# Attention phase: head sums normalised channel by channel through DRAM, with query, key and input work moved to GpSimd

## The chip, the cores and the metric

The kernel runs on one core of a Trainium2 chip. The metric is the device time of one execution in microseconds (us), the median of three runs. The trace is that of one further execution.

## The reference, cut to what matters

For 32 batches of 512 tokens with 256 channels: a layer norm, then causal attention with 16 heads of 16 channels, and a mixture of experts; both are added to the input.

```python
xn = _layernorm(x, axis=-1)
# attention
att = jnp.einsum('bhqd,bhkd->bhqk', q, k) * (1.0 / math.sqrt(D)) + bias[None]   # causal, with slopes
att = jax.nn.softmax(att, axis=-1)
y = jnp.einsum('bhqk,bhkd->bhqd', att, v)
attention = y.transpose(0, 2, 1, 3).reshape(B, T, C) @ w_proj.T
# experts: softmax router, the two best of 8 experts with a capacity, relu(buf @ W1 + b1) @ W2 + b2
x = x + attention + experts
```

## The kernel before, in words

The program has three phases one behind the other: attention, routing, experts. Only attention is changed.

Attention is a software pipeline. One turn works on one batch i, and there are 32 turns; turns 1 to 29 are one hardware loop. A turn has 24 points k = 0 to 23: eight pairs of heads, and for each pair three units r = k mod 3. Three pairs of PSUM banks, `units`, are shared by the scores and the maxima. At each point, every engine runs its own hand-written list, and semaphores join the lists:

- TensorE (PE): waits until VectorE has done the maxima of point k-2, then `scores` (L890, L895) of pair k//3 into one bank pair; waits until ScalarE has done the exponentials of point k-1, then `score_maxima` (L874) of the pair four ahead; then the point's piece, if it has one. Pieces are: queries and keys of the next batch (`qk`, L781, points 1, 3, 5, 7), its values (L781, points 9, 11), the sums of probabilities times values (`weighted_sums`, L909, of head group g at points 8, 14, 20 and at 2 of the next turn, the second part two points later), the turn of a group's sums to token-major (`turn_y`, L919, four transposes in float32, points 12, 18, 0, 6), the transposes of the normalised sums (L796, y_hl, points 13, 15), the projection of the batch before (L781, wp, points 17, 19), the transposes of the batch after next (L796, xhl, points 21, 23). Every even group also has a small transpose `turn_c` (L881, points 2, 8, 14, 20).
- VectorE (DVE): at each point `maximum` (L566), which reads the maxima's scores with a mask: two instructions of 384 and two of 128 columns at r = 0, two of 256 at r = 1, two of 512 at r = 2. Around it: `negate` (L577, L580), `low_qk` (L553), `normalise` (L588 reciprocal, L590 product) of each group, the layer norm's statistics (L507 to L525), `scale_x` (L534), copies of transposes from PSUM (`keep_xt` L541, `keep_yt` L598), `add_input` (L607), maxima of expert weights (L647).
- ScalarE (ACT): the exponentials (L732) of each point, and ahead of them copies out of PSUM (`keep_xt` L692, `keep_yt` L697, `high_qk` L705, `keep_v` L712, `keep_c` L721, `keep_y` L739).
- GpSimd (POOL): `place_v` (L483), the split of x and y into two float16 parts (L465/L467, L474/L476), the root of the layer norm (L448 to L455).
- SyncE (SP) issues all DMAs of this phase on one queue, in a written order: queries and keys go to DRAM and come back stacked, `rows_c` (L375) puts each group's maxima into rows of `q_st`, four transfers a group, before the scores of that group may start.

Here "c(k)" is the `turn_c` matmul of point k, and S(k), M(k) are the first scores and maxima matmuls of point k.

## Time and profile before

| | us |
|---|---|
| median of 3 runs | 2746.03 (2743.14 to 2746.72) |
| profiled execution, its own time | 2747.28 |
| its span in the trace | 2745.4 |
| attention phase in the trace | 0 to about 1552 |
| one turn of the loop | 45.42 |

Busy time of the whole span: PE 87%, DVE 73%, ACT 60%, POOL 22%. The attention phase alone is much fuller on DVE than the experts' phase. In the rows below, a window row gives for each engine its busy us and (x) the number of instructions, then the granted TensorE clock as a share of full speed (1.00 is 2.4 GHz, 0.50 is 1.2 GHz), the mean busy share of the DMA engines and GB/s. A timeline row is: start, duration, engine, line, operation, output<-input, shape, count, and in brackets how long the engine sat idle before it and what released it.

### The profile page before, as it was taken

What the parts mean: (1) busy time and instruction counts of PE and PEld (TensorE: products, weight loads), DVE (VectorE), ACT (ScalarE), POOL (GpSimd) and SP (SyncE); (2) the same over time, 40 slices, a digit from 0 to 9 for tenths busy, and PEclk for the clock granted to TensorE, in tenths of its full rate; (3) what the DMA queues carried; (4) which work ended last, traced back from release to release, by engine and by line L of the source; (5) the groups of instructions that cost most, each with busy time, mean ns of one, the idle gap of its engine ahead of it and who ended that gap; (6) DMA issues with size and microseconds to landing.
All of it is one profiled execution on the core that took longest, in us unless ns stands there. A gap on an engine that the chain in (4) does not pass through costs nothing. (4 is left out here: it accounts for less than half of the span.)

```text
span 2745.4 us, 78482 instructions
## 1 busy us (share of the span) xinstructions
PE 2395.1 (87%) x27012; PEld 1500.4 (55%) x27012; DVE 1997.3 (73%) x6471; ACT 1652.0 (60%) x2455; POOL 611.4 (22%) x935
## 2 busy tenths in 40 slices
PE   2699999999999999999999409999989998999991
PEld 1344444444444444444444206777767776777771
DVE  2899999999999999999999494445545554555542
ACT  1466666666666666666666435666656665666660
POOL 2022222221212121222221000031313232222224
PEclk9899999999999999999999659999999999999996
DMA  2243434343343434343433352233433433343434
GB/s 89 84 143 113 141 117 137 123 131 128 125 135 119 140 114 140 114 140 114 142 114 110 125 174 74 63 113 113 127 112 114 126 119 115 110 131 116 122 98 140
DMA packets 261655, 329.73 MB, mean 120 GB/s; under 512 B 36154, under 2 KB 217962, under 8 KB 261354
## 3 DMA queue, kind: packets, MB, share of 16 engines
q1 hardware_dynamic: 249204, 293.96, 33.0%
q0 software_dynamic: 12288, 33.57, 4.1%
q8 instruction: 106, 1.74, 0.3%
q14 instruction: 57, 0.47, 0.1%
HBM read 204.67 MB, written 121.63 MB: 119 GB/s over the span
## 5 line engine op out<-in xcount | busy, mean ns | idle before, releaser
L566 DVE CUSTOM_DVE_ANT_0 units<-units,mask_q 128x384 f32<-128x384 f32 (+3 forms) x2048 | 949.6, 517 | 44.4 <-PE units L874 38.6
L732 ACT ACTIVATE probs<-units,scales 128x1024 f32<-128x1024 f32 (+1 forms) x768 | 742.1, 968 | 275.0 <-PE units L895 272.7
L1557 PE MATMUL ps_h<-xb,w1s 128*128 128x320 f16 x3072 | 502.9, 300 | 1.1 <-DVE xb L1444 0.7
L1419 ACT ACTIVATE relu<-ps_h,b1s,scales 128x320 f32<-128x320 f32 x512 | 315.9, 617 | 311.0 <-PE ps_h L1557 306.3
L1379 POOL DMA_INDIRECT yg<-y_scratch,rows_q x256 | 271.7, 1061 | 900.7 <-DMA y_scratch<-yo 483.5
L1461 DVE TENSOR_TENSOR hs<-relu,hs 128x640 f16<-128x640 f32 x256 | 209.2, 823 | 307.4 <-ACT hs L1419 307.4
L1570 PE MATMUL ps_o<-w2s,hs 128*128 128x256 f16 x3072 | 419.4, 273 | 7.6 <-DVE yo L1471 7.6
L1557 PEld LDWEIGHTS ps_h<-xb,w1s 128*128 128x128 f16 x3072 | 295.5, 98 | 103.4 <-ACT hs L1419 1.1
L1570 PEld LDWEIGHTS ps_o<-w2s,hs 128*128 128x128 f16 x3072 | 298.9, 98 | 74.1 <-DVE yo L1471 10.3
L909 PE MATMUL ps_y<-probs,v_ones 128*32 128x512 f32 (+3 forms) x4096 | 332.6, 443 | 6.2 <-DVE y_nrm L590 6.2
L1419 ACT ACTIVATE hs<-ps_h,b1s,scales 128x320 f16<-128x320 f32 x512 | 311.6, 609 | 0.0
L890 PE MATMUL units<-q_st,k_st 53*128 53x512 f16 (+3 forms) x2048 | 296.4, 305 | 7.0 <-DMA q_st<-c_rows 4.1
L874 PE MATMUL units<-k_st,q_st 51*128 51x384 f16 (+3 forms) x2048 | 270.1, 301 | 34.4 <-ACT probs L732 20.0
L566 DVE DVE_READ_ACCUMULATOR2_ANT maxima<- 128x1 f32 x2048 | 286.9, 140 | 0.0
L895 PE MATMUL units<-maskT 64*128 64x64 bf16 (+1 forms) x4096 | 229.7, 202 | 0.0
L781 PE MATMUL ps_m<-xT,wa 128*128 128x512 f16 x768 | 193.9, 390 | 32.6 <-DVE xT L541 26.0
L1540 PE MATMUL ps_x<-place,xg 128*128 128x320 f16 x1024 | 164.8, 305 | 62.7 <-DMA xg<-xhl_scratch 48.3
L895 PEld LDWEIGHTS units<-maskT 64*128 64x128 bf16 x4096 | 190.0, 96 | 50.8 <-issue 1.3
L1483 DVE SCALAR_TENSOR_TENSOR spare<-yg,weight,spare 128x256 f32<-128x256 f32 x256 | 106.9, 479 | 145.9 <-DMA spare<-acc_scratch 111.8
L890 PEld LDWEIGHTS units<-q_st,k_st 53*128 53x128 f16 x2048 | 98.5, 93 | 189.0 <-issue 143.3
L909 PEld LDWEIGHTS ps_y<-probs,v_ones 128*32 128x32 f32 x4096 | 110.3, 109 | 158.0 <-issue 128.1
L705 ACT ACTIVATE qk_rows<-ps_m,scales 128x512 f16<-128x512 f32 x128 | 88.0, 687 | 123.8 <-PE ps_m L781 123.3
(140 smaller groups left out, 2629.6 us busy)
## 6 DMA issues: line engine op xcount, KB each, us to landing
qk_scratch<-qk_rows SPq DMA_DIRECT2D x128, 256.0 KB, 2.3
xg<-xhl_scratch SPq DMA_DIRECT2D x64, 512.0 KB, 3.9
q_st<-qk_scratch SPq DMA_DIRECT2D x256, 96.0 KB, 2.2
k_st<-qk_scratch SPq DMA_DIRECT2D x256, 96.0 KB, 2.2
xin<-x SPq DMA_DIRECT2D x32, 512.0 KB, 4.1
xhl_scratch<-xhl SPq DMA_DIRECT2D x32, 512.0 KB, 2.6
qk_scratch<-qk_rows SPq DMA_DIRECT2D x128, 128.0 KB, 2.0
w_share<-w SPq DMA_DIRECT2D x64, 256.0 KB, 5.0
```

Of the source, the lines that this page charges most:

```text
L566: last = dve.tensor_tensor_reduce(out=tile, in0=tile, in1=mask_q[:, T - n:T], scale=1.0, scalar=-3e38, op0=ALU.add, op1=ALU.max, accum_out ...
L732: act.activation(probs[:, g % 2, 2 * jj:2 * jj + 2, r * T:r * T + size], units[:, S_SLOT[r], :, 0:size], ACT.Exp, scale=sc(S_INV)).then_in ...
L781: last = pe.matmul(out, left(l, c), right(r, c), start=(n == 0), stop=(n == len(terms) - 1), skip_group_check=True)
L874: last = pe.matmul(units[:, M_SLOT[r], s, at:at + n], q_st[rows, pr, qt * P:n], k_st[rows, pr, 0:n], start=True, stop=True, skip_group_che ...
L890: pe.matmul(units[:, S_SLOT[r], s, at:at + size], k_st[rows, pr, kt * P:(kt + 1) * P], q_st[rows, pr, kt * P:T], start=True, stop=False, s ...
L895: last = pe.matmul(units[:, S_SLOT[r], s, at:at + n], maskT[rows, 1, half], maskT[rows, 0, half, 0:n], start=False, stop=(half == 1), skip ...
L909: last = pe.matmul(ps_y[32 * j:32 * j + 32, kt * P:T], v_ones[:, kt, g * HPG + j, :], probs[:, g % 2, j, P_OFF[kt]:P_OFF[kt] + T - kt * P] ...
L1379: pool.indirect_dma_start(yg[:, k, j], None, y_dram[odd], bass.IndirectOffsetOnAxis(ap=rows_q[:, k, bb, j:j + 1], axis=0)).then_inc(yg_lan ...
L1419: last = act.activation(dst, ps_h[:, k % H_BANKS, 0:GS], ACT.Relu, bias=b1s[:, e, m:m + 1], scale=sc(UP_SC))
L1461: dve.tensor_tensor(hs[:, half, 1, at:at + 2], relu[:, at:at + 2], hs[:, half, 0, at:at + 2], ALU.subtract).then_inc(h_lo, 1)
L1557: last = pe.matmul(ps_h[:, k % H_BANKS, 0:GS], w1s[:, l, c, e, at:at + P], xb[:, r, c, e].rearrange("p b s -> p (b s)"), start=(n == 0), s ...
L1570: last = pe.matmul(ps_o[:, t, 0:C], hs[:, half, l, k, lo:hi], w2s[:, r, half * MH + k, e], start=(half == 0 and k == 0 and n == 0), stop=( ...
```

## The change

The sums stay channel-major. ScalarE copies each group's sums out of PSUM into one of two buffers; SP stores them to DRAM (`y_raw`), reads back the 16 heads' row of sums as 128 x 64, and the values as channels x tokens. VectorE takes one reciprocal of 128 x 64 a turn; SP stores it and reads it back repeated over each head's 16 channels; VectorE then normalises all channels with one instruction of 128 x 1024, and GpSimd splits the result right into `yT`. `turn_y`, the transposes of y and both `keep_yt` are gone. ScalarE keeps queries and keys whole (`qk32`), and GpSimd makes both float16 parts; GpSimd also runs `scale_x`. `rows_c` has two transfers a group in place of four. The pieces of the turn and SP's list are rearranged.

```diff
-        Y_TURNED_AT = (13, 15)
-        PROJECT_AT = (17, 19)
-        X_TURNED_AT = (21, 23)
+        X_TURNED_AT = (15, 17)
+        PROJECT_AT = (19, 21)
+        STATISTICS_AT = (3, 4, 5, 6)
+        RECIPROCALS_AT, NORMALISE_AT = 10, 15
 # SP
+                def store_y(b, g):
+                    sp.wait_ge(y_kept, 4 * b + g + 1)
+                    sp.dma_start(y_raw[b, g], y_sums[:, g % 2]).then_inc(y_stored[g % 2], 16)
+                def load_y(b):
+                    for n in range(2):
+                        sp.wait_ge(y_stored[n], 32 * (b + 1))
+                    ...
+                    sp.dma_start(sums[:], parts[1, 0].rearrange("h (e t) -> h e t", e=P // NH)).then_inc(sums_in, 16)
+                    ...
+                    for c in range(NC):
+                        ...
+                        sp.dma_start(y_cols[:, c], values).then_inc(y_in, 16)
+                def store_rec(b):
+                    sp.wait_ge(y_rec_made, b + 1)
+                    sp.dma_start(rec_dram[b]..., y_rec[:]).then_inc(rec_stored, 16)
+                def load_rec(b):
+                    sp.wait_ge(rec_stored, 16 * (b + 1))
+                    ...
+                    for c in range(NC):
+                        heads = rec_dram[b, HALF * c:HALF * c + HALF].rearrange("(h o) t -> h o t", o=1)
+                        sp.dma_start(y_recs[:, c], heads.to_broadcast([HALF, HD, T])).then_inc(recs_in, 16)
 # GpSimd
+                def split_qk(b, n):
+                    ...
+                    pool.tensor_copy(qk_rows[:, h, qk, 0, :], qk32[:, n % 2]).then_inc(qk_hi, 1)
+                    ...
+                    pool.tensor_tensor(qk_rows[:, h, qk, 1, :], qk32[:, n % 2], qk_rows[:, h, qk, 0, :], ALU.subtract
+                                       ).then_inc(qk_lo, 1)
-                    pool.tensor_copy(y_hl[:, 0], y_nrm[:]).then_inc(y_split, 1)
+                    pool.tensor_copy(yT[:, 0], y_cols[:]).then_inc(y_split, 1)
 # VectorE
+                def reciprocals(b):
+                    dve.wait_ge(sums_in, 16 * (b + 1))
+                    ...
+                    dve.reciprocal(y_rec[:], sums[:]).then_inc(y_rec_made, 1)
+                def normalise(b):
+                    dve.wait_ge(y_in, 16 * NC * (b + 1))
+                    dve.wait_ge(recs_in, 16 * NC * (b + 1))
+                    dve.scalar_tensor_tensor(y_cols[:], y_cols[:], sc(Y_SC), y_recs[:], ALU.mult, ALU.mult).then_inc(y_normed, 1)
+                        if k - 1 == X_TURNED_AT[1]:
+                            keep_xt(i + 2)
 # TensorE
-                        pe.wait_ge(yt_hi, b + 1)
-                        pe.wait_ge(yt_lo, b + 1)
+                        if norm:
+                            pe.wait_ge(xt_lo, b + 4)
+                        ...
+                        pe.wait_ge(y_split, 2 * b + 2)
-                            pe.wait_ge(y_normed, 4 * b + g)
+                            pe.wait_ge(y_kept, 4 * b + g)
```

On PE, from the piece of point 17 to the piece of point 19, before: the first projection, point 18 with `turn_y` (L919), point 19 with the second projection.

```order
L781 MATMUL ps_m<-wp,yT 128x256 x12
...
L890 MATMUL units<-q_st,k_st 128x512 x2
...
L874 MATMUL units<-k_st,q_st 128x384 x2
L874 MATMUL units<-k_st,q_st 128x128 x2
L919 MATMUL ps_y<-ident,y_sums 128x128 x4
...
L890 MATMUL units<-q_st,k_st 128x384 x2
...
L874 MATMUL units<-k_st,q_st 128x256 x2
L781 MATMUL ps_m<-wp,yT 128x256 x12
```

The same stretch now:

```order
L836 MATMUL ps_m<-ident,xhl 128x128 x8
...
L922 MATMUL units<-q_st,k_st 128x512 x2
...
L906 MATMUL units<-k_st,q_st 128x384 x2
L906 MATMUL units<-k_st,q_st 128x128 x2
...
L922 MATMUL units<-q_st,k_st 128x384 x2
...
L906 MATMUL units<-k_st,q_st 128x256 x2
...
L821 MATMUL ps_m<-wp,yT 128x256 x12
```

Point 17 now ends with the second part of x's transposes, point 18 has no piece, and the first projection stands at point 19. It writes the bank `ps_m` that the transposes filled, so it waits for `keep_xt` on DVE.

On DVE, from `negate` of point 17 to the maxima of point 19, now:

```order
L650 SCALAR_TENSOR_TENSOR c_hl<-maxima,c_hl 128x2x8
L629 REGISTER_ALU
L636 ISA units,maxima<-units,mask_q 128x384
L636 ISA maxima 128x1
L636 ISA units,maxima<-units,mask_q 128x384
L636 ISA maxima 128x1
L636 ISA units,maxima<-units,mask_q 128x128
...
L616 ISA
L617 COPY xT<-ps_m 128x1024
L629 REGISTER_ALU
L636 ISA units,maxima<-units,mask_q 128x256
```

The copy `keep_xt`, which stood ahead of the maxima of point 0, stands behind the maxima of point 18. Before, behind `negate` of point 17 stood the last `scale_x` and `add_input` of the first projection:

```order
L580 SCALAR_TENSOR_TENSOR c_hl<-maxima,c_hl 128x2x8
L534 TENSOR_SCALAR xs<-xin,mv,rstd 128x256
...
L607 SCALAR_TENSOR_TENSOR acc<-ps_m,scales,x_res 128x512
L559 REGISTER_ALU
L566 ISA units,maxima<-units,mask_q 128x384
```

On SP, from `rows_c` of group 2 to `rows_c` of group 3, now:

```order
L378 DMA q_st<-c_rows 2x8x128 x2
L403 ISA
L403 DMA rec_scratch<-y_rec 128x64
...
L383 DMA y_raw<-y_sums 128x512
...
L412 DMA y_recs<-rec_scratch 128x1x512
...
L356 DMA qk_scratch<-qk_rows 128x512
...
L370 DMA q_st<-qk_scratch 48x2x512
...
L378 DMA q_st<-c_rows 2x8x128 x2
```

Before, between the two sets of rows stood only the stores of the second keys and their four stacking loads. Each transfer of rows was `1x8x128 x4` and is `2x8x128 x2`. Now the store of the reciprocals, a store of sums and the two loads of the reciprocals stand between, each behind its wait.

## Rows read from the trace of the kernel before

**Rows 1.** Windows: one turn cut at c(14), c(20), c(2); and turn 29.

```profile
706.83:718.03 11.20, 10.53 (x133) 6.05 (x134) 10.68 (x42) 6.96 (x9) 2.69 (x6) 1.00 0.18 59
718.03:729.16 11.13, 9.68 (x124) 4.83 (x124) 10.74 (x42) 7.16 (x9) 1.22 (x1) 1.00 0.38 123
729.16:752.25 23.09, 22.19 (x269) 11.46 (x269) 21.79 (x89) 16.57 (x23) 6.63 (x16) 1.00 0.49 163
1406.30:1451.70 45.40, 42.38 (x526) 22.32 (x524) 43.19 (x172) 30.69 (x40) 10.53 (x21) 1.00 0.38 128
```

**Rows 2.** Groups of instructions by form, attention phase: busy us, mean ns | idle.

```profile
L553 DVE SCALAR_TENSOR_TENSOR qk_rows<-ps_m,scales,qk_rows 128x512 f16<-128x512 f32 x128 | 95.3, 744 | 24.2 <-ACT qk_rows L705 24.1
...
L919 PE MATMUL ps_y<-ident,y_sums 128*128 128x128 f32 x512 | 83.9, 286 | 1.9 <-ACT y_sums L739 1.9
```

**Rows 3.** Timeline of PE, points 6, 7 and 12.

```profile
739.25 0.28 PE L874 MATMUL units<-k_st,q_st 51*128 51x256 f16 x2
...
749.07 0.39 PE L890 MATMUL units<-q_st,k_st 53*128 53x512 f16 x2
```

**Rows 4.** Timeline of ACT: the two exponentials of points 6 and 7.

```profile
738.09 2.25 ACT L732 ACTIVATE probs<-units,scales 128x1024 f32<-128x1024 f32 x2
```

**Rows 5.** Timeline of PE: sums, a projection, S(21), M(21) and M(23).

```profile
707.51 1.71 PE L909 MATMUL ps_y<-probs,v_ones 128*32 128x512 f32 x16
...
712.65 1.47 PE L781 MATMUL ps_m<-wp,yT 128*128 128x256 f16 x12
...
720.35 0.39 PE L890 MATMUL units<-q_st,k_st 53*128 53x512 f16 x2
...
720.66 0.38 PE L874 MATMUL units<-k_st,q_st 51*128 51x384 f16 x4
...
723.95 0.39 PE L874 MATMUL units<-k_st,q_st 51*128 51x512 f16 x2 [0.54 <-ACT probs L732]
```

**Rows 6.** Timeline of DVE, from `add_input` to the maxima of point 0.

```profile
719.17 0.14 DVE L566 DVE_READ_ACCUMULATOR2_ANT maxima<- 128x1 f32 x1
...
721.20 0.57 DVE L566 CUSTOM_DVE_ANT_0 units<-units,mask_q 128x384 f32<-128x384 f32 x1
...
722.69 0.14 DVE L566 DVE_READ_ACCUMULATOR2_ANT maxima<- 128x1 f32 x1
...
724.61 0.69 DVE L566 CUSTOM_DVE_ANT_0 units<-units,mask_q 128x512 f32<-128x512 f32 x1
...
725.87 0.14 DVE L566 DVE_READ_ACCUMULATOR2_ANT maxima<- 128x1 f32 x1
...
726.76 0.69 DVE L541 COPY xT<-ps_m 128x1024 f16<-128x1024 f16 x1 [0.27 <-issue]
727.37 0.56 DVE L566 CUSTOM_DVE_ANT_0 units<-units,mask_q 128x384 f32<-128x384 f32 x1
```

**Rows 7.** Groups by form: those nearest to the added operations.

```profile
L467 POOL TENSOR_TENSOR xhl<-xs,xhl 128x1024 f16<-128x1024 f32 x32 | 68.2, 2130 | 2.6
...
L1110 DVE TENSOR_TENSOR t<-spare,one 128x1024 f32<-128x1024 f32 x1 | 1.2, 1224 | 0.0
```

**Rows 8.** DMA issues: count, KB each, median us to landing.

```profile
xin<-x SPq DMA_DIRECT2D x32, 512.0 KB, 4.1
...
acc_scratch<-acc SPq DMA_DIRECT2D x64, 256.0 KB, 2.1
```

**Rows 9.** Timeline of ACT and PE behind the last turn.

```profile
1536.96 0.60 ACT L739 ACTIVATE y_sums<-ps_y 128x512 f32<-128x512 f32 x1 [3.51 <-PE ps_y L909]
...
1544.47 2.72 PE L781 MATMUL ps_m<-wp,yT 128*128 128x256 f16 x12 [0.87 <-DVE yT L598]
```

**Rows 10.** Windows at the start of turn 31, columns as in rows 1.

```profile
1496.00:1498.00 2.00, 0.68 (x14) 0.39 (x14) 1.93 (x12) 1.22 (x2) 0.00 (x0) 1.00 0.64 195
1498.00:1500.00 2.00, 1.79 (x17) 0.68 (x21) 1.97 (x9) 0.83 (x2) 0.00 (x0) 0.68 1.02 378
```

**Rows 11.** Timeline of PE: the sums of point 2 in turn 31.

```profile
1499.01 3.21 PE L909 MATMUL ps_y<-probs,v_ones 128*32 128x512 f32 x16
```

More of the change, by code:

```diff
@@ L404, in turn @@
                         store_q(i + 1, 0)
-                    rows_c(i, 1)
+                    if not first:
+                        store_y(i - 1, 3)
                     if front:
                         store_k(i + 1, 0)
+                    if not first:
+                        load_y(i - 1)
+                    if front:
                         stack_qk(i + 1, 0)
@@ L410, in turn @@
                     rows_c(i, 2)
+                    if not first:
+                        store_rec(i - 1)
+                    store_y(i, 0)
+                    if not first:
+                        load_rec(i - 1)
                     if front:
@@ L457, in root, with scale_x @@
                     assert own.n == ROOT_STEPS
+                def scale_x(b):
+                    pool.wait_ge(root_made, ROOT_STEPS * (b + 1))
+                    apart(pool)
+                    for j in range(NT):
+                        last = pool.tensor_scalar(xs[:, j, :], xin[:, j, :], mv[:, j, 0:1], rstd[:, 2, j:j + 1],
+                                                  ALU.subtract, ALU.mult)
+                    last.then_inc(xs_made, 1)
+                def split_qk(b, n):
+                    h, qk = n // 2, n % 2
+                    if not first_batch(b):
+                        pool.wait_ge(qk_stored[h], 64 * b)
+                    pool.wait_ge(qk_kept, 4 * b + n + 1)
+                    apart(pool)
+                    pool.tensor_copy(qk_rows[:, h, qk, 0, :], qk32[:, n % 2]).then_inc(qk_hi, 1)
+                    pool.wait_ge(qk_hi, 4 * b + n + 1)
+                    apart(pool)
+                    pool.tensor_tensor(qk_rows[:, h, qk, 1, :], qk32[:, n % 2], qk_rows[:, h, qk, 0, :], ALU.subtract
+                                       ).then_inc(qk_lo, 1)
                 def split_x(b):
@@ L667, in _ @@
                     guess(b)
-                    if b == 1:
-                        keep_xt(0)
-                    for j in range(NT):
-                        scale_x(b, j)
-                for n in range(4):
-                    low_qk(0, n)
+                    keep_xt(b)
                 dve.wait_ge(r_ready, 1)
@@ L681, in _ @@
                 run_turns(dve, turn)
-                normalise(NB - 1, 2)
-                normalise(NB - 1, 3)
-                keep_yt(NB - 1)
+                reciprocals(NB - 1)
+                normalise(NB - 1)
                 add_input(NB - 1, 0)
@@ L913, in weighted_sums @@
                         last.then_inc(pv_ready, 1)
-                def turn_y(b, g):
-                    pe.wait_ge(y_kept, 4 * b + g + 1)
-                    for j in range(NT):
-                        last = pe.transpose(ps_y[:, j * P:(j + 1) * P], y_sums[:, j * P:(j + 1) * P], ident32[:])
-                    last.then_inc(y_turned, 1)
                 def piece(i, k, first, norm, front):
@@ L940, in piece @@
                             weighted_sums(b, g, (k - SUMS_AT[g]) // 2)
-                        over = SUMS_AT[g] + 4
-                        if over < POINTS and k == over and not (late and first):
-                            turn_y(b, g)
-                        if over >= POINTS and k == over - POINTS and not first:
-                            turn_y(i - 1, g)
                 def turn(i, first=False, norm=True, front=True):
@@ L968, in turn @@
                         piece(i, k, first, norm, front)
-                transpose_x(0, 0, False)
-                transpose_x(0, 1, False)
+                    if not first:
+                        pe.wait_ge(p_kept, 2 * i)
+                transpose_x(0, 0)
+                transpose_x(0, 1)
                 for n in range(4):
```

231 lines of the change are left out of this document (104 added, 127 removed).

## Prediction, made before the changed kernel ran

> **What bounds the kernel now.** I read the windows first, then the timeline of each engine through one turn. One turn of attention takes 11.20 + 11.13 + 23.09 = 45.42 us, and PE is busy for 42.4 us of it, DVE for 43.2, ACT for 30.7, POOL for 10.5; turn 29 reads the same as the turn in the middle that I cut in three [rows 1]. The reader should see that two engines are nearly full and neither is full: they hand work to each other at each of 24 points. So a us taken from either is worth less than a us, and what it is worth is read from the chain through the points. The chain has three links, all in the code: S(k) waits for the maxima of k-2 on DVE, M(k) waits for the exponential of k-1 on ACT, a piece waits for whoever empties `ps_m`.
>
> How quick the links are: M(21) starts at 720.66 and DVE starts on it at 721.20, 0.54 later; its four instructions end at 722.69, so 1.49 at r = 0; at r = 2 they last from 724.61 to 725.87, 1.26 [rows 5, 6]. From the end of a maximum to c(2) at 729.16 it is 0.3: maxima 0 start at 727.37, plus 1.49 is 728.86 [rows 1, 6]. S(21) to M(23) is 3.60 (720.35 to 723.95): the second of these points waits in M for ACT, which has an exponential, a copy of 1024 columns and one more exponential to do [rows 5].
>
> **What the change takes away and adds.** `turn_y`: 83.9 us over 128 sets, 0.66 each, four a turn [rows 2]. `low_qk`: 95.3 over 128, 0.74 each, four a turn [rows 2]. With the transposes of y, `scale_x`, `normalise` and `keep_yt`, PE loses 3.5 us a turn and DVE about 7, of which one product of 1024 columns (1.22 by the nearest row [rows 7]; between 1.2 and 1.3 with the scale) and a reciprocal of 64 columns (under that) give back 1.7. If work were all, the turn would fall to about 41 us. I walk the chain instead, in the three parts of rows 1.
>
> Part A, c(2) to c(14), 23.09 now. `turn_y` at point 6 lies in the shadow of the exponential: the two exponentials of points 6 and 7 run from 738.09 for 2.25 us, the first ends at about 739.20, and M(7) starts at 739.25 [rows 3, 4]. Without `turn_y`, M(7) starts at the same moment behind the queries and keys of point 5; the 0.6 us becomes idle time. Point 12 is the same. What is left is small: about 0.3 of waits for DVE ahead of point 12. From S(12) at 749.07 to c(14) at 752.25 it is 3.18 now, because DVE is behind [rows 1, 3]. With DVE free it is 0.31 (S to M) + 0.54 + 1.49 + 0.3 = 2.64. So part A wins 0.3 + 0.5 = 0.8 and is 22.3.
>
> Part B, c(14) to c(20), 11.20 now. To S(15) it is 2.32, as from c(20) at 718.03 to S(21) at 720.35 [rows 1, 5]. Points 15 to 17 get what points 21 to 23 have now, both transposes of x and the sums between, so S(15) to M(17) is 3.60. Then the new order bites. The first projection at point 19 writes `ps_m`, so it waits for `keep_xt`, and DVE has that copy behind the maxima of point 18: 0.54 + 1.26 (maxima 17) + 0.47 (`negate`: 725.87 to about 726.34) + 1.49 (maxima 18) + 0.69 (the copy [rows 6]) + 0.15 (handover, my estimate) = 4.60. Then the projection, about 1.40 of its 1.47 [rows 5]. Sum: 2.32 + 3.60 + 4.60 + 1.40 = 11.92, 0.7 longer than now, though three pieces left. PE has only points 18 and 19 without piece to do in those 4.6 us.
>
> Part C, c(20) to c(2), 11.13 now. To DVE's start on maxima 21: 2.32 + 0.31 + 0.54 = 3.17. From there to the end of maxima 23, 721.20 to 725.87 is 4.67 now [rows 6], and an `add_input` comes into it, 0.66 (0.75 less what overlaps the next). Then `negate` and a small maximum 0.7 (now 1.50 until 727.37, with the copy in it), 1.49 and 0.3. Sum 3.17 + 4.67 + 0.66 + 0.7 + 1.49 + 0.3 = 10.99, 0.1 less.
>
> The turn: 22.3 + 11.9 + 11.0 = 45.2, against 45.42. Over 29 turns that is 6 us. I give each part 0.3 us of error, so 44.5 to 46 a turn.
>
> **What hides the rest.** GpSimd: four splits of half of 1.04 + 2.13, that is 1.6 each, and `scale_x`, between 1 and 4 us for 1024 columns by its copy and its two-tensor product [rows 7]; its sum is 20 to 23 us in 45, and x's parts are due at points 15 and 17, some 3 us after they are made. If that cover is gone, the transposes stall PE. The y path: reciprocal at point 10, a store of 32 KB of about 2 us (the 256 KB store lands in 2.1 [rows 8]), two loads of together 512 KB in 4.1 by the row of the same size, 0.5 of issue each: 8 us against the 8.5 from point 10 to point 15. `rows_c` of group 3 stands behind them in the queue and, by the same sums, lands when point 18 wants it, with nothing to spare. Halving the transfers of rows takes 1.3 us of issue away and is worth nothing by itself.
>
> The ends: the y path behind the last turn has nothing to hide it. Now it is 7.5 us from `keep_y` to the first projection (1536.96 to 1544.47 [rows 9]). Then: 0.6, store 2.6, load 2.6, reciprocal 0.6, store 2.5, loads 4.6, product 1.25, split 3.2, together 17; less 1 for the `turn_y` ahead of the last sums: 8 more. Turns 0, 30 and 31, which have fewer pieces, win some 5. Net 3 lost.
>
> **The clock.** At the start of turn 31 PE has 0.68 us of work in one window of 2 us; the granted clock then falls from 1.00 (2.4 GHz) through 0.68 to its half, 1.2 GHz [rows 10]. The 16 matmuls of sums that start there take 3.21 us; the same take 1.71 at full clock [rows 5, 11]. A fall costs 1.5 us where PE is the one waited for. In the loop of before this never happens: turn 29 reads 1.00. But the loop has no gap like the one of part B. After the change PE does only points 18 and 19 in the 4.6 us before the projection, twice 0.31 + 0.31 us. S(19) waits for maxima 17 until 0.54 + 1.26 + 0.3 = 2.1 us in, point 19 takes 0.6, and the remaining 1.9 us are one gap. That is as thin as turn 31's. And what follows, projection, sums, projection, is what DVE's maxima 21 wait for. So I expect a fall in most turns, 1.5 us less a little: +1.3 a turn net of the 0.2 won.
>
> **Forecast.** 29 x 1.3 = 38, plus 3, on 2745.4 of span: 2786; the profiled execution stands 1.3 us above the median (2747.28 against 2746.03), so the same figure serves for the median within its error. One fall a turn: 2770 to 2805; a second fall at points 0 and 1 (S(1) waits for maxima 23, some 1.1 us behind the 0.6 of point 0) in every other turn: up to 2830.
>
> **Rivals.**
> 1. No falls. The gap is then harmless: 45.2 a turn, 2743, from 2725 to 2765 with the error of the parts. For it: a gap of 1.9 us is shorter than those of turn 31's start taken together. Against: the thin stretch is as long.
> 2. Faster. The place is part B: if the projection did not wait for maxima 18 (because DVE gets to them at once, PE's M(17) coming earlier than ACT allows by my sum), it would start up to 1.9 us sooner, and DVE's freed 5 us would carry through part C. 43.5 a turn: 2746 - 29 x 1.9 + 3 = 2694. It decides the sign from 0.3 us a turn on, with no falls. For it: PE and DVE both have less to do. Against: every term of the 4.60 is a row.
> 3. Late transfers. The reciprocals' way round through DRAM ends behind point 15, or `rows_c` 3 behind point 18, by 1 to 2 us of 45: 2775 to 2805 without any fall, up to 2840 with. The DMA engines are busy for 0.38 of a turn [rows 1], and the change adds 2.1 MB (four stores, two loads of values and two of reciprocals, 256 KB each). The Trainium skill, page "DMA: Bandwidth & Descriptors", section "Why a DMA increments its semaphore by 16 and not by 1", says that a transfer is spread over the largest number of engines up to 16 that divides the slowest dimension of both sides. The repeated load has 8 heads there, so by it only 8 engines work and the load would take longer than a plain one of its size; no row of this trace has such a load.
> 4. GpSimd and VectorE in each other's way. GpSimd's two-tensor product of 1024 columns takes 2.13 us [rows 7]; DVE works nearly without pause in this phase, mostly on PSUM. The new product on DVE reads SBUF twice. If it waited for a split of GpSimd, that is 2.1 us more at point 15, of which maxima 15 pass on about 1.5: 2746 + 29 x 1.5 = 2790. The Trainium skill, page "SBUF — State Buffer", section "SBUF: two separate sides", states such an exclusive lock between GpSimd and a VectorE instruction with two SBUF inputs for the whole instruction; no row of this trace has the two side by side. By my sum GpSimd is idle when the product runs, so this chance is counted into rival 3's.
>
> **Chances.** Falls in most turns 0.45; no falls and about the same 0.22 (of this half is faster than 0.2%, or 5 us, which is about what a measurement of this kernel can tell); faster as in rival 2, 0.17; late transfers 0.16. Range 2712 to 2830: it leaves out the better part of rival 2 and the worst of rivals 1 and 3 together. The likeliest case's own range is 2770 to 2805. Faster 0.28, same 0.10, slower 0.62.
>
> **What would show it.** In the trace after: turns of 46.5 to 47 us; a wait of about 1.9 us of the first wp matmul for DVE xT; granted clock below 1.00 in the windows of each turn, and sums that last 2 to 3 us behind it; PE idle at points 6, 7, 12, 13 for ACT. Windows at 1.00 throughout with turns of 45 would make rival 1 true. A wait of the product for DMA y_recs, or of scores for c_rows, would make rival 3 true. I am wrong if the wait at point 19 is short.

## The result, and the profile after

The changed kernel takes 2875.24 us (median of 4, 2873.51 to 2876.02) against 2746.38 for the kernel before (2743.14 to 2748.45): a ratio of 1.0471, interval 1.0459 to 1.0484. It is slower, as forecast, but by 129 us and not by 40. The profiled execution has a span of 2871.7 us against 2745.4.

The copies of c into `c_rows` on ScalarE mark points 2, 8, 14 and 20 in every turn, so their starts cut the trace into the parts of the prediction. From c(14) of turn 1 to c(14) of turn 30 it is 162.30 to 1478.84 us before and 164.97 to 1588.48 after: 29 turns of 45.40 and of 49.09, 107 us more. The head is 2.7 us later. From c(14) of turn 30 to the last sum with the input it is 91.7 us instead of 72.8, 18.9 more. What comes behind the attention takes back 2.

One turn of after, cut as in [rows 1] by PE's transposes of c, and in the fourth row part B of the turn before. Columns: stretch, length, busy time of PE, PEld, DVE, ACT, POOL, granted clock, DMA share, GB/s:

```profile
703.16:717.84 14.68, 10.48 (x126) 5.72 (x126) 12.24 (x40) 7.44 (x10) 7.98 (x6) 0.88 0.45 146
717.84:729.27 11.43, 9.43 (x117) 4.49 (x116) 9.87 (x36) 6.90 (x9) 0.00 (x0) 1.00 0.33 105
729.27:751.56 22.29, 20.19 (x252) 10.17 (x253) 18.64 (x82) 15.46 (x22) 14.38 (x28) 1.00 0.66 205
652.93:668.97 16.04, 11.97 (x126) 6.35 (x126) 12.23 (x40) 7.43 (x10) 7.98 (x6) 0.72 0.41 139
```

Part A (c(2) to c(14)) has the length forecast, 22.29, and part C (c(20) to c(2)) is 0.4 above its forecast in this turn. The loss is part B: 14.7 us in some turns, 16.0 in others, against 11.20 before. As means of 28 turns the three parts are 22.29, 15.02 and 11.70, where they were 23.09, 11.20 and 11.11. What happens in part B stands in three timelines. First GpSimd and VectorE around point 15 (start, length, operation, idle time before it):

```profile
701.19 3.62 POOL L515 TENSOR_SCALAR xs<-xin,mv,rstd 128x256 f32<-128x256 f32 x3
705.05 1.04 POOL L537 CAST xhl<-xs 128x1024 f16<-128x1024 f32 x1 [0.24 <-POOL xs L515]
706.17 2.13 POOL L539 TENSOR_TENSOR xhl<-xs,xhl 128x1024 f16<-128x1024 f32 x1
```

```profile
706.20 3.18 DVE L663 SCALAR_TENSOR_TENSOR y_cols<-y_cols,scales,y_recs 128x1024 f32<-128x1024 f32 x1 [0.74 <-issue]
709.30 0.55 DVE L636 CUSTOM_DVE_ANT_0 units<-units,mask_q 128x384 f32<-128x384 f32 x1
```

`scale_x` takes GpSimd four times 1.21 us, 4.84 in all, and comes behind the last step of the root and the last split of keys. A turn later, whole:

```profile
746.06 0.20 POOL L507 TENSOR_TENSOR rstd<-rstd 128x4 f32<-128x4 f32 x1
746.47 0.61 POOL L525 CAST qk_rows<-qk 128x512 f16<-128x512 f32 x1 [0.21 <-DMA qk_scratch<-qk_rows]
747.23 1.16 POOL L528 TENSOR_TENSOR qk_rows<-qk,qk_rows 128x512 f16<-128x512 f32 x1
748.37 4.84 POOL L515 TENSOR_SCALAR xs<-xin,mv,rstd 128x256 f32<-128x256 f32 x4
```

So the split of x meets the product of y. The product lasts 3.18 us and ends 1.08 behind the end of GpSimd's subtraction (708.30). It is held: in the loop it starts behind the subtraction in 19 of 28 turns, and in each of them it ends 1.08 behind the subtraction's end, whenever it started; in the other nine it starts first, and the lengths are exchanged. One such turn, GpSimd and then VectorE:

```profile
1050.76 3.14 POOL L539 TENSOR_TENSOR xhl<-xs,xhl 128x1024 f16<-128x1024 f32 x1
```

```profile
1050.62 1.28 DVE L663 SCALAR_TENSOR_TENSOR y_cols<-y_cols,scales,y_recs 128x1024 f32<-128x1024 f32 x1 [0.56 <-issue]
```

Then PE in the same turn as the first pair:

```profile
707.38 0.86 PE L941 MATMUL ps_y<-probs,v_ones 128*32 128x256 f32 x16
710.99 0.28 PE L922 MATMUL units<-q_st,k_st 53*128 53x256 f16 x2 [2.75 <-DVE maxima L636]
...
711.79 1.04 PE L836 MATMUL ps_m<-ident,xhl 128*128 128x128 f16 x8
...
716.42 1.48 PE L821 MATMUL ps_m<-wp,yT 128*128 128x256 f16 x12 [1.40 <-DVE xT L617]
```

The maxima of point 15 stand behind the product, and S(17) waits 2.75 us for them (the expectations call this the wait at point 16, whose work it follows). The clock falls (windows of 1 us from 710.73: 0.71, 0.50, 0.50, 0.58, then 1.00), the eight transposes take 1.04 instead of 0.62, and then comes the forecast wait for `keep_xt`. In the turns of 16.0, nine of the 28, the wait at S(17) is the same, but the clock stays low through the projection, which takes 2.74 instead of 1.48; in the one of the fourth row it is at 0.50 from 660.5 until 669.5.

The turns in which the product starts first are hardly shorter (13.8 to 14.7, eight of the nine at least 14.3). There S(17) waits only 0.5 to 0.7 us, but GpSimd's split of y comes earlier, and in eight of the nine its subtraction (1054.96 to 1057.09 in the turn below) meets the small `negate` of point 17. VectorE and then PE, in the turn of the exchanged lengths:

```profile
1055.79 1.33 DVE L647 TENSOR_SCALAR c_hl<-maxima 128x16 f16<-128x16 f32 x1
```

```profile
1059.67 2.74 PE L821 MATMUL ps_m<-wp,yT 128*128 128x256 f16 x12 [3.12 <-DVE xT L617]
```

The negation takes 0.17 us elsewhere. Behind it the maxima of point 18 and `keep_xt` come late, the projection waits 3.12 us in one piece, and the clock falls there.

The drain, behind the last exponential, SP's issues first, then VectorE, then PE; it answers to [rows 9]:

```profile
1657.38 0.34 SPq L403 DMA_DIRECT2D rec_scratch<-y_rec  x1
1663.78 1.27 SPq L412 DMA_DIRECT2D y_recs<-rec_scratch  x2
```

```profile
1669.48 1.28 DVE L663 SCALAR_TENSOR_TENSOR y_cols<-y_cols,scales,y_recs 128x1024 f32<-128x1024 f32 x1 [12.13 <-DMA y_recs<-rec_scratch]
```

```profile
1674.27 2.72 PE L821 MATMUL ps_m<-wp,yT 128*128 128x256 f16 x12 [22.49 <-POOL yT L548]
```

### The profile page after: what moved, and what is told of

It is laid out like the page before. It is cut to its first block and busy times, and to the rows that moved or that the text cites. A ratio compares the mean times of both kernels' runs of the same rounds, so it can differ in the third digit from the quotient of the medians.

```text
span 2871.7 us, 77362 instructions
## 1 busy us (share of the span) xinstructions
PE 2345.0 (82%) x25988; PEld 1442.4 (50%) x25988; DVE 1897.5 (66%) x5991; ACT 1622.7 (57%) x2423; POOL 997.3 (35%) x1319
## 3 DMA queue, kind: packets, MB, share of 16 engines
q8 instruction: 105, 1.72, 0.3%
## 5 line engine op out<-in xcount | busy, mean ns | idle before, releaser
L775 ACT ACTIVATE probs<-units,scales 128x1024 f32<-128x1024 f32 (+1 forms) x768 | 734.6, 967 | 343.6 <-PE units L927 341.5
L922 PE MATMUL units<-q_st,k_st 53*128 53x512 f16 (+3 forms) x2048 | 310.1, 318 | 113.7 <-DVE maxima L636 108.9
L906 PE MATMUL units<-k_st,q_st 51*128 51x384 f16 (+3 forms) x2048 | 284.3, 316 | 62.2 <-ACT probs L775 51.0
L525 POOL CAST qk_rows<-qk 128x512 f16<-128x512 f32 x128 | 78.2, 611 | 690.2 <-ACT qk L749 645.2
L927 PE MATMUL units<-maskT 64*128 64x64 bf16 (+1 forms) x4096 | 239.6, 208 | 0.0
L927 PEld LDWEIGHTS units<-maskT 64*128 64x128 bf16 x4096 | 197.3, 99 | 58.2 <-issue 11.2
```

The costliest lines, as they stand in the source:

```text
L775: act.activation(probs[:, g % 2, 2 * jj:2 * jj + 2, r * T:r * T + size], units[:, S_SLOT[r], :, 0:size], ACT.Exp, scale=sc(S_INV)).then_in ...
L906: last = pe.matmul(units[:, M_SLOT[r], s, at:at + n], q_st[rows, pr, qt * P:n], k_st[rows, pr, 0:n], start=True, stop=True, skip_group_che ...
L922: pe.matmul(units[:, S_SLOT[r], s, at:at + size], k_st[rows, pr, kt * P:(kt + 1) * P], q_st[rows, pr, kt * P:T], start=True, stop=False, s ...
L927: last = pe.matmul(units[:, S_SLOT[r], s, at:at + n], maskT[rows, 1, half], maskT[rows, 0, half, 0:n], start=False, stop=(half == 1), skip ...
```

## Experiments

The theory after reading this, with three parts. Hold: a GpSimd instruction on SBUF keeps certain VectorE instructions waiting. Order: the projection waits for `keep_xt`, which stands behind the maxima of point 18. Clock: a gap on PE makes the granted clock fall, and what follows pays. The rivals: VectorE is simply full (work), or the product waits for its reciprocals (DMA). "Turn" below is the mean of 28 turns in the profile; after has 49.11, before 45.42.

| run | us | ratio to before, interval | turn |
|---|---|---|---|
| e1_norm17 | 2901.57 | 1.0574 (1.0554 to 1.0593) | 50.01 |
| e2_early | 2822.91 | 1.0279 (1.0253 to 1.0306) | 47.41 |
| e3_scale | 2836.89 | 1.0341 (1.0320 to 1.0363) | 48.08 |
| e4_both | 2786.76 | 1.0155 (1.0135 to 1.0174) | 46.26 |
| e5_scale11 | 2813.34 | 1.0247 (1.0225 to 1.0269) | 47.32 |
| e6_amax | 2791.02 | 1.0175 (1.0156 to 1.0193) | 46.45 |
| e7_fill | 2840.81 | 1.0354 (1.0333 to 1.0375) | 47.98 |
| e8_rows4 | 2875.85 | 1.0481 (1.0457 to 1.0506) | 49.06 |
| e9_recs | 2860.32 | 1.0436 (1.0418 to 1.0453) | 48.86 |
| e10_scale10 | 2810.62 | 1.0249 (1.0232 to 1.0266) | 47.06 |
| e11_share | 2785.57 | 1.0157 (1.0139 to 1.0174) | 46.39 |
| e12_all | 2781.73 | 1.0143 (1.0126 to 1.0160) | 46.38 |
| e13_qk_alone | 2741.33 | 0.9993 (0.9980 to 1.0005) | 45.28 |
| e14_scale_alone | 2811.57 | 1.0254 (1.0236 to 1.0273) | 47.75 |
| e15_both_old_y | 2811.84 | 1.0255 (1.0237 to 1.0274) | 47.71 |
| e16_fill13 | 2728.57 | 0.9954 (0.9935 to 0.9972) | 44.77 |

**The hold and the place of the product.**

```
-        RECIPROCALS_AT, NORMALISE_AT = 10, 15
+        RECIPROCALS_AT, NORMALISE_AT = 10, 17
```

> The kernel after, with VectorE's product of y and the reciprocals moved from point 15 to point 17 and nothing else. Theory H (hold): in the kernel after the product takes 3.18 us where it starts beside GpSimd's subtraction of x (706.17 to 708.30) and 1.28 where it starts ahead of it, so GpSimd's two-tensor instruction holds VectorE up. At point 17 that subtraction has ended, so the product takes 1.28 in every turn and PE's wait of 2.75 us at point 16 falls under 0.7. But GpSimd's split of y now starts only after point 17, meets the negation or the copy of xT, and holds one of those for up to 2 us, so the time stays near that of after: 2860 to 2890 us, the loss in another place. Rival W (work alone, no hold): the product costs 1.28 wherever it stands and nothing is held; then the wait of the projection shrinks with PE's at 16 and the time falls by 29 x 1.9, to about 2820. Rival D (DMA): the product waits for the reciprocals to land (about 0.7 us idle before it); at point 17 this idle time is gone, 29 x 0.7 = 20 us faster, the product's length as before.

The product takes 1.28 us in every turn, and the hold moves to the negation behind it: 16 columns that take 0.17 us elsewhere take 1.95 beside GpSimd's subtraction of y (723.30 to 725.42). VectorE and then PE:

```profile
720.78 1.28 DVE L663 SCALAR_TENSOR_TENSOR y_cols<-y_cols,scales,y_recs 128x1024 f32<-128x1024 f32 x1
...
723.51 1.95 DVE L647 TENSOR_SCALAR c_hl<-maxima 128x16 f16<-128x16 f32 x1
```

```profile
728.01 2.74 PE L821 MATMUL ps_m<-wp,yT 128*128 128x256 f16 x12 [3.88 <-DVE xT L617]
```

So theory H is right about the place, and rival W (work alone) is out; so is rival D's gain of 20 us. The time, 2902, is above the 2860 to 2890 that I had written: the two waits of after have become one of 3.88 us, and the projection runs at half clock in every turn.

**The order, the scaling, and both.** Two edits and their sum:

```
                         evacuate(i, k, first, front)
+                        if norm and k - 1 == X_TURNED_AT[1]:
+                            keep_xt(i + 2)
                         if head:
                             maximum(*head, r)
```

```
+        SCALE_AT = (11, 11, 12, 12)
...
+                        for j in range(NT):
+                            if k == SCALE_AT[j]:
+                                scale_x(i + 2, j)
```

> The kernel after, with VectorE's copy of the low half of xT taken ahead of the maxima of point 18 instead of behind them. Theory O (order): the projection at point 19 waits for this copy, which has 1.49 us of maxima ahead of it; the wait of 1.40 us (in other turns 1.3 or 3.1) shrinks by up to 1.49, so 1.3 to 1.5 us a turn and 40 us in all, about 2835; where the gap falls under what makes the clock fall, another 1 to 1.5 us a turn, down to 2795. Theory H (the hold alone is the loss): the copy moves, but the wait of 2.75 us at point 16 stands and the clock still falls there, so no more than 1.4 a turn is won: 2835. Rival: no gain (within 5 us of 2875), because maxima 18 then come later and S(20) waits for them instead.

> The kernel after, with the scaling of x given back to VectorE (two of its four instructions behind the maxima of point 11, two behind those of point 12; 0.41 us each in the kernel before, 1.21 each on GpSimd in the kernel after). Theory H with late GpSimd: GpSimd's four take 4.84 us and push its split of x into the product at point 15; with them gone the split ends about 1.5 to 2.5 us earlier, the product takes 1.28 us without idle time before it, and PE's wait at point 16 falls from 2.75 to under 1 us: 2.0 to 2.7 won in most turns less 0.8 for the added work of VectorE, so about 29 x 1.5 = 45 less, 2830. Rival W: VectorE is simply full in this stretch; 1.64 us of work come back to it and the time rises to 2890 or more.

> Both edits together: scaling of x on VectorE at points 11 and 12, and the copy of xT ahead of the maxima of point 18. If the hold and the order are two separate losses, their gains add: 2875 - 45 - 40 = 2790, and if no gap is left that makes the clock fall, 1 to 1.5 us a turn more, down to 2750, near the kernel before. If they are one chain (VectorE's work between point 14 and the projection), the sum is less than the parts: about 2825.

e2 wins 1.7 us a turn: the projection starts without a wait, partly at half clock (1.99 us), while S(17) still waits 2.77 us. e3 wins 1.0: the product takes 2.37, and not the 1.28 expected, still beside the subtraction (684.32 to 686.44), because GpSimd's cast starts 0.7 us behind c(14) instead of 1.9, which is not early enough. e4 wins 2.85, the sum of the two (2.7). Order and hold are separate losses. In e4 part B is 11.57 us in the 12 of 28 turns at full clock, with the product still held, and 12.0 to 12.4 in the turns with a fall.

**Product freed, and the clock instead.**

```
-        SCALE_AT = (11, 11, 12, 12)
+        SCALE_AT = (11, 11, 11, 11)
```

> The run with both edits (scaling on VectorE at points 11 and 12, early copy of xT), but all four scaling instructions behind the maxima of point 11. In the run with both edits GpSimd's subtraction of x still ended at 856.92 and the product beside it lasted 2.33 us instead of 1.28. Here x is scaled some 0.8 us earlier at the same work. Theory H: the hold ends when the subtraction ends, so the product lasts about 1.3 to 1.6, S(16) comes 0.8 earlier, and the falls of the clock that were left in about every third turn go: 2760 to 2770. Rival (work alone sets it): same work, same time, 2787 within 5. Rival: the four in a row delay the maxima of point 12 and what is won at 15 is lost there: 2787 to 2795.

> The run above (all four at point 11), and VectorE's two reductions of the shares of the later weights (0.68 us each) moved from points 21 and 22 to points 8 and 10, where VectorE stood idle 0.44 and 0.69 us. In the stretch from c(20) to c(2) PE waits 0.30 + 1.00 + 0.65 us for maxima; so up to 1.3 us a turn off that stretch, less 0.25 where the first one comes too late: about 1.0 x 29 = 30 us below the run above, 2735, which would be under the kernel before (2744). Rival: ScalarE or the pieces bound that stretch right behind, and only 0.3 a turn is won: 2755.

In e5 the product is 1.28 us in every turn, and part B takes 10.68 us in the four turns at full clock, so what was left of the hold cost 0.9 a turn. Yet the kernel is 27 us slower than e4. Four scalings in a row (1.38 us) delay the maxima of point 12, c(14) waits 1.50 us for them close behind a wait of 0.76 for ScalarE, and the clock falls there in most turns. The same wait stands in e6. PE of e6 in one turn, and windows behind c(14) of the turn before it (columns as above):

```profile
804.18 0.28 PE L912 MATMUL units<-k_st,q_st 51*128 51x256 f16 x2 [0.76 <-ACT probs L781]
...
805.96 0.28 PE L919 MATMUL units<-ident,c_hl 128*32 128x128 f16 x1 [1.50 <-DVE maxima L637]
```

```profile
759.00:761.00 2.00, 2.00 (x16) 0.51 (x16) 1.27 (x5) 0.84 (x2) 1.30 (x1) 0.50 0.76 256
761.00:763.00 2.00, 2.00 (x14) 0.33 (x8) 1.40 (x3) 0.00 (x0) 0.48 (x1) 0.50 0.19 64
763.00:765.00 2.00, 2.00 (x20) 1.20 (x18) 0.87 (x3) 1.15 (x2) 1.92 (x2) 0.55 0.00 0
```

PE is busy throughout at 0.50, and VectorE has idle time (1.27, 1.40 and 0.87 us of work in windows of 2): the part is bound by a slow PE. The second rival of e5 had the place right; that the clock falls in the gap and makes the loss larger than the gain stood in none of the three.

e6 takes 22 us off e5, less than the 30 I had written; its places are points 8 and 10 for the two reductions. The stretch c(20) to c(2), by the copies of c, is 10.95 in every turn. In e5 it is 11.5 in the eight turns at full clock, but 12.0 to 12.5 in the other 20, for there is a second fall in it. PE of e5 at point 23, and the window behind it:

```profile
652.85 0.50 PE L928 MATMUL units<-q_st,k_st 53*128 53x384 f16 x2 [1.00 <-DVE maxima L637]
```

```profile
654.00:656.00 2.00, 2.00 (x5) 0.65 (x6) 2.00 (x11) 0.94 (x1) 0.00 (x0) 0.50 0.52 134
```

So the two reductions (0.68 us each) cost 0.55 a turn as work and 0.65 more through the clock, and e6 loses part of that again elsewhere.

**The clock by itself.** PE repeats products for the maxima into the same place, in the gaps:

```
-                            score_maxima(*head, r)
+                            score_maxima(*head, r, {16: 21, 19: 9}.get(k, 1))
```

> The kernel after, with PE's product for the maxima of point 16 written 21 times and that of point 19 9 times instead of once, the same values to the same place, to fill the gaps of 2.75 and 1.40 us ahead of S(17) and the projection with work that nobody waits for. Theory C (clock): the granted clock then stays at 1.00, the work at half clock from 711 to 714.5 (and to 670 in the longer turns) is done at full speed; the longer turns lose their 1.6 us and the others about 0.5, because there VectorE is behind: 29 x 1.2 = 35 less, about 2840. The product of y still takes 3.18. Rival: clock falls cost nothing because VectorE is the one waited for: 2875 within 5. Rival: the added work itself comes on the path: above 2880.

2840.81, as theory C had it. In the turn from 692 to 706 every window of 2 us reads 1.00, and the projection takes 1.48 behind a wait of 1.09. Useless work that PE does in a gap wins 34 us, with nothing else changed. In that kernel part B is at full clock in 27 of 28 turns: 14.24 us in the 21 where the product is held, 13.6 in six where it starts first. Against the 10.68 of e16 below, that is about what the hold, with the scaling on GpSimd, and the order cost without the clock.

**The rows, and the reciprocals.** e8 writes the rows of c in four transfers again:

> The kernel after with the rows of c written by four transfers of one row each instead of two of two rows. All theories: SP's queue issues 1.3 us more a group; PE's waits for c_rows in the kernel after sum to 1.7 us in all, so nothing moves: 2875 within 8. If the queue were the bound at points 12 or 18 (rival 3 of the prediction), it would be slower by 10 or more.

2875.85: no difference, the edit is worth nothing. It shows one thing more: SP issues the load of the reciprocals 0.6 us later against c(14), the product starts 0.8 later (medians), now behind the subtraction in every turn, and still nothing is lost. Idle time ahead of a product that will be held costs nothing. e9 makes the reciprocals at point 8 and moves their store and load forward in SP's queue:

```
+                    if not first:
+                        store_rec(i - 1)
                     rows_c(i, 2)
                     if not first:
-                        store_rec(i - 1)
+                        load_rec(i - 1)
                     store_y(i, 0)
-                    if not first:
-                        load_rec(i - 1)
```

> The kernel after, with the reciprocals at point 8 instead of 10 and, in SP's queue, their store ahead of the rows of group 2 and their load ahead of the store of y, group 0. Question: in the kernel after VectorE stands idle 0.4 to 1.4 us ahead of the product, and the product starts 4.2 to 5.0 us behind the last issue of y_recs. Theory D: it waits for that transfer. Then here, with the load issued about 1.5 us earlier, the idle time is gone, the product starts ahead of GpSimd's subtraction of x in nearly every turn and lasts 1.28 (GpSimd's then lasts about 3.2). What is won, 0.7 + 1.9 us, is only partly kept, because the split of y then meets the negation: 2845 to 2870. Theory H2: it is GpSimd's cast of x (ends at 706.09, product at 706.20) that holds the start; then the idle time stays, since the cast stays where it is, and so does the time: 2875 within 5.

Of the 28 products of the loop 21 take 1.28 to 1.77 us, and some start without idle time (948.98), inside GpSimd's cast. So it is not the cast that holds the start, and the idle time belongs to the transfer, as theory D says. It is not gone, though: 0.5 us in the median where it was 0.7, for the load is issued only 0.3 earlier against c(14), and not 1.5. Once started inside the cast (948.58 to 949.62), the product is still held by it: 1.72 instead of 1.28. The time is in the range written, and the gain is small because in 19 turns the negation of point 17 is now held (1.2 to 1.33).

**All mends together.** e10: scaling at points 10 and 11. e11: also the two reductions at points 1 and 2 of the next turn. e12: also the edit of e9.

> Early copy of xT, and the scaling on VectorE behind the maxima of points 10 and 11, two each. All four at point 11 made the product short (1.28 us in every turn) but left a wait of 1.50 us for VectorE at c(14) right behind 0.76 for ScalarE, and the clock fell to its half for the 4 us behind it. Theory C (the placing of the waits on PE decides through the clock): point 10 has 0.69 us of VectorE idle, so two instructions cost nothing there, the wait at c(14) is 0.5 to 0.85, the clock stays up in most turns and the product is short: 2750 to 2765. Rival: the scaling at point 10 meets GpSimd's subtraction of the keys (1.16 us, some 0.3 behind) and is held by it for up to 1.2 us: 2780 to 2800.

> The run above with the two reductions of the shares (0.68 us each) moved from points 21 and 22 to points 1 and 2 of the next turn, where VectorE is idle 0.29 and 0.86 us. Moved to points 8 and 10 they took 0.55 us off the stretch c(20) to c(2) (11.50 to 10.95) and cost it elsewhere. Here little is lost at the new place: 0.3 to 0.55 a turn, 9 to 16 us below the run above, 2740 to 2755. Rival: same as above within 5, if the stretch from c(2) on takes the 0.5 back.

> The run above with the reciprocals' edit too (point 8, store and load earlier in SP's queue). If the product already starts without idle time there, nothing changes: within 5 us of the run above. If VectorE is now so early at point 15 that it waits for the reciprocals by some tenths, up to 0.5 a turn is won: 2730 to 2750, and then below the kernel before.

e10: 2811, the rival's case, and above its 2780 to 2800. VectorE, and GpSimd's subtraction of the keys beside it:

```profile
667.50 1.62 DVE L611 TENSOR_SCALAR xs<-xin,mv,rstd 128x256 f32<-128x256 f32 x2
...
675.85 1.28 DVE L664 SCALAR_TENSOR_TENSOR y_cols<-y_cols,scales,y_recs 128x1024 f32<-128x1024 f32 x1 [0.35 <-issue]
```

```profile
667.82 1.16 POOL L521 TENSOR_TENSOR qk_rows<-qk,qk_rows 128x512 f16<-128x512 f32 x1
```

The first two scalings take 1.62 us instead of 0.73 (the second one 1.29 instead of 0.41, in every turn), and c(14) waits 1.53. e11 wins 25 us (expected: 9 to 16), because in e10 the stretch c(20) to c(2) holds a fall of the clock in 16 of 28 turns and in e11 in none: 11.94 us become 10.84. e12 is the same as e11: 4 us less, with intervals that overlap, and turns of 46.38 and 46.39. Its product started without idle time already. None of the three comes near the 2730 to 2765 that I had hoped for, as the clock still falls behind c(14).

**Parts of the change added alone to the kernel before**, and the filled gap. e13 is `split_qk` with its buffer `qk32`; e14 is `scale_x` on GpSimd and no more; e15 both, y as before.

```
                     if norm:
                         root(i + 2)
+                        scale_x(i + 2)
                         split_x(i + 2)
```

> The kernel before with only the splitting of q and k moved to GpSimd (ScalarE keeps the full value, GpSimd casts and subtracts); y and x as before. VectorE loses 4 x 0.74 us a turn, in the stretch from c(2) to c(14), and gets nothing back. In the kernel after this stretch fell from 22.96 to 22.22 by the rows of the copies of c. Theory Y (the loss is the new way of y and its neighbours): here the turn is 0.5 to 0.75 shorter: 2744 - 29 x 0.6 = 2727, faster than before. Rival: GpSimd's subtractions hold VectorE's instructions with SBUF inputs (normalisation, scaling, negation) and the gain goes: 2744 within 5.

> The kernel before with only the scaling of x moved to GpSimd (4 x 1.21 us there instead of 4 x 0.41 on VectorE at points 14 to 17). VectorE loses 1.6 us between c(14) and c(20), where PE is busy 10.7 of 11.2 us, so at most 0.4 a turn is won: 2732 to 2744. Rival: GpSimd's split of x comes from 713 to 716 instead of 716 to 719 and its subtraction holds the negation or the sum with the input at points 17 and 18: up to 1 us a turn lost, 2744 to 2770.

> The kernel before with both moves to GpSimd, y still turned on PE and normalised in four parts on VectorE. VectorE has 4.6 us a turn less. Theory Y: no loss, the gains of the two add: 2715 to 2735; then all of the change's loss is the new way of y and the order that goes with it. Rival G (GpSimd's load is the loss): slower than before, 2760 or more.

e13 is the same as before within its interval; its turn is 0.14 shorter, where theory Y had 0.5 to 0.75. e14, which only takes 1.6 us of work a turn from VectorE, costs 67 us, as much as half of the change's loss and far more than the 26 of its rival, which had the mechanism right. e15 is the same as e14: theory Y is false. GpSimd, VectorE and PE of e14:

```profile
692.84 2.13 POOL L475 TENSOR_TENSOR xhl<-xs,xhl 128x1024 f16<-128x1024 f32 x1
```

```profile
692.86 2.14 DVE L579 TENSOR_SCALAR c_hl<-maxima 128x16 f16<-128x16 f32 x1
```

```profile
696.12 2.74 PE L779 MATMUL ps_m<-wp,yT 128*128 128x256 f16 x12 [1.82 <-DVE acc L609]
```

The subtraction of x now starts 7.5 us behind c(14) (10.3 in the kernel before: 717.11 against 706.83), and there it meets the negation of point 17, in every turn of the loop. 0.17 us of work becomes 2.14, the second projection waits 1.82 us for VectorE, and it runs at half clock (window from 696 to 698: 0.50). In the eight of 28 turns in which the clock stays at 1.00, part B is 12.44: the hold alone costs 1.2 us. In the others it is 13.1 to 13.5. The turn is 2.3 us longer.

Last, e12 with PE's product at point 13 written ten times:

```
-                            score_maxima(*head, r)
+                            score_maxima(*head, r, {13: 10}.get(k, 1))
```

> The run with all mends (2782), with PE's product for the maxima of point 13 written ten times instead of once, to fill 1.0 of the 1.5 us gap ahead of c(14) behind which the clock falls to its half in nearly every turn (windows of 0.50 for 4 us, the sums of 1.71 us taking 3.2). Theory C: the clock stays at 1.00 and the 1.1 to 1.5 us of the fall come back: turns of 45.5 to 45.2, 2782 - 35 = 2747, level with before. Rival: VectorE is the bound there and the clock costs nothing: 2782 within 5.

2728.57 us: 53 below e12, where 35 was expected, and 0.5% below the kernel before, ratio 0.9954 (0.9935 to 0.9972). The gap itself, in which 1.0 us of filler now stands, and a window behind it:

```profile
828.79 1.27 PE L920 MATMUL units<-k_st,q_st 51*128 51x256 f16 x20 [0.32 <-ACT probs L788]
...
830.60 0.23 PE L927 MATMUL units<-ident,c_hl 128*32 128x128 f16 x1 [0.55 <-DVE maxima L637]
```

```profile
832.00:834.00 2.00, 2.00 (x30) 0.88 (x22) 1.55 (x5) 0.57 (x2) 0.40 (x1) 1.00 0.76 263
```

All windows from 828 to 842 read 1.00, and part B is 10.68 us in every turn of the loop, where e12 has 12.0 to 13.3. e12's turn of 46.38 becomes 44.77: 1.6 us a turn were the fallen clock. So with the order mended, the product free and the gap filled the new form is the faster one, 44.77 a turn against 45.42.

## Why the prediction was right and wrong

- **Part A, forecast 22.3**: measured 22.29, in the mean too. The transposes of y at points 6 and 12 were in ScalarE's shadow, as said (in the trace of after PE waits 0.76 for `probs` at 739.36 and at 750.78).
- **"By my sum GpSimd is idle when the product runs": wrong, and the step that failed.** `scale_x` takes 4.84 us where the working let 1 to 4 stand, and it comes behind the root and the last split of keys, so the subtraction of x ends at 708.30 in the turn shown, when VectorE has been free for the product since 705.46. I summed GpSimd's work over the turn and did not place it. The hold then made the product 2.64 us in the median (1.28 to 3.26), where 1.2 to 1.3 was priced, or it held the negation of point 17 instead. At full clock, with the product held (e7), part B is 14.24 where the sum says 11.92.
- **Rival 4** named this mechanism and gave it no chance of its own; its 1.5 us a turn left out the clock. It is broader than I took it: e14 shows an instruction with one tensor input of 16 columns that takes 2.14, and e10 a scaling of 256 columns that takes 1.29. The Trainium skill, page "SBUF — State Buffer", section "SBUF: two separate sides", names two kinds of VectorE instruction that share the lock with GpSimd, those with two SBUF inputs and those in a two-port mode, and says that whichever starts first keeps it "for the whole instruction". I used only the first kind. The exchanged lengths above (3.18 beside 2.13, 1.28 beside 3.14) agree with the second half of the rule. The same page, section "Who interferes with whom", lists `tensor_scalar`, the operation of the negation and of the scaling, among those that can enter a two-port mode; that they were held for this reason is the page's reading, no run here varies their types.
- **Part B, forecast 11.9 and 1.5 for a fall, 13.4**: measured 15.02 in the mean, 13.8 to 16.0. The wait of the projection for `keep_xt` was forecast as 1.9; it is 1.3 to 1.4 behind a held product and 3.0 to 3.1 behind a held negation, and e2 showed the order to be worth 1.7 a turn. In front of the shorter wait came 2.75 at S(17), the hold.
- **The clock**: right in kind. A fall in every turn was forecast at 1.5 us; e7 gives 34 / 29 = 1.2 a turn back, e16 1.6. The place was right in part: in the eight turns with a held negation it falls in the wait at the projection, as forecast. In the 19 with a held product it falls at S(17), and in nine of these it lasts through the projection.
- **Part C, forecast 10.99**: 11.43 in the turn shown, 11.70 in the mean. VectorE's reductions at points 21 and 22 stand in its chain; moved away they give 0.55 at full clock (11.50 to 10.95, by the copies of c). The sum had them only as they lay before. In some turns of after the fallen clock reaches into this part; e7 takes 0.2 off it.
- **The ends, forecast 3**: 21.6 (2.7 + 18.9). The drain's terms add up to 18 and not to the 17 written; measured, it is 22.4 (the last `keep_y` starts at 1651.84, the projection at 1674.27). The store of the reciprocals, priced 2.5, was waited for from 1657.38 to 1663.78; 512 KB of values and 512 KB of x had been issued just ahead of it, and no run tests whether they were the reason. The repeated load, with its issue, took until 1669.48 (5.7, priced 4.6). The rest of the ends lies in turns 30 and 31, which I did not take apart further.
- **Rival 3**: the rows were not late (e8). The reciprocals were, by the 0.7 us (median) in which VectorE stands idle ahead of the product. But a product 0.8 later still (e8) costs nothing, and a load 0.3 earlier (e9) gives 15 us, there with the product first in 21 turns of 28 instead of nine. No run takes the lateness away alone.
- **The range** ended at 2830, on falls alone or on late transfers with falls; the hold added itself to a fall in every turn. The sign was forecast from the order and the clock, and both were there; the hold, priced at nothing because GpSimd was summed as idle, is a loss of the same sign, and took the time out of the range.

The sum over the misses in the span: loop 3.69 instead of 1.3 a turn, 69 us; ends 18.6; together 88, less 2 behind the attention: 2786 becomes 2872.

What the mends give in us a turn: order 1.7, scaling back on VectorE 1.0, both 2.85 of 3.69. e12 leaves 0.96 over before; e16, which gives back 1.6 of clock, is 0.65 under it.

## What to carry to other kernels

Work that is moved to GpSimd must be placed on the time line, not summed: ask what VectorE runs at that very moment, for an instruction of 0.17 us becomes one of 2.14 beside a long GpSimd one. Letting the held instruction start first is not yet a gain: here GpSimd's next subtraction held the next instruction in turn, and part B stayed at 14.3 to 14.7 in eight turns of nine. Where PE's granted clock can fall, price a gap by what runs behind it, at both clock levels, and look at waits that stand close together (0.76 and 1.50 us in e5); freeing one engine only to lengthen PE's gap elsewhere loses more than it wins (e5 against e4). Cheap repeated matmuls in a gap that PE has anyway test this in one run, and here they were worth 34 and 53 us.

## What the runs showed of the hardware that I had not expected

A held instruction shows no idle time ahead of it: the wait is inside its own length, so it looks like slow work (0.17 to 2.14, 1.28 to 3.26). VectorE's maxima, which read PSUM and one SBUF operand, are not held: 0.56 for 384 columns at 953.08 in the kernel after, beside GpSimd's subtraction, 0.57 elsewhere. GpSimd's scaling of 256 columns takes 1.21 us against 0.41 on VectorE, three times as long. In the loop of after the product starts 4.2 to 5.0 us behind the end of SP's second issue of the repeated load (two of 256 KB), where 512 KB read plainly land 4.2 behind their issue. And 18 extra matmuls a turn can make a kernel faster (e16).
